# Writing out the hardware loop over batches of a decoder layer

### What does this kernel compute?

```python
x = layernorm(x + self_attention(x, wq, wk, wv))       # softmax over queries, triangular
q = (x @ Wq + bq)   # 32 x 56 x 128, split into 16 heads of 8
k = (ctx @ Wk + bk) # 32 x 1500 x 128
v = (ctx @ Wv + bv)
attn = softmax(clip(q @ k.T * 8**-0.5, -10000, 10000)) # over the 1500 keys
x = layernorm(x + (attn @ v) @ Wo + bo)
x = layernorm(x + moe(x, Wr, W1, W2))                  # 8 experts, top 2, capacity 560
```

### What was edited?

On all five engines (TensorE, VectorE, ScalarE, GpSimd and the queue that issues the DMAs), the 33 periods are written out one after another with constant batch numbers, in place of two, a loop and seven.

```diff
         def periods(eng, period):
 
-            for b in range(2):
-                period(b, b, 0)
-            with eng.Fori(0, 2) as i:
-                for j in range(2, 14):
-                    period(i * 12 + j, j % 2, i * 6 + j // 2)
-            for b in range(B - 6, B + 1):
+            for b in range(B + 1):
                 period(b, b % 2, b // 2)
```

### What does the profiler show before the change?

The page is one execution under the profiler, slowest core; times in us unless marked ns, Lnnn a source line. Parts: engine busy times, 40 slices in busy tenths (PEclk is TensorE's granted clock), DMA queues, the critical chain, the costliest instruction groups (busy, mean ns, idle before and its releaser), DMA issues.

```text
span 941.1 us, 28147 instructions
## 1 busy us (share of the span) xinstructions
PE 894.5 (95%) x10439; PEld 736.6 (78%) x10439; DVE 718.5 (76%) x1481; ACT 629.3 (67%) x1081; POOL 366.0 (39%) x351
## 2 busy tenths in 40 slices
PE   5789999999999997999999999999999899999995
PEld 4657787878888875877878888877887778999894
DVE  6667787777777774777777777777777767777997
ACT  3666777777777775777777777777775544545554
POOL 6553443333333332333333333333355431113992
PEclk8999999999999998999999999999999999999998
DMA  6559666655566666366655566666646001002331
GB/s 146 115 117 210 143 145 145 148 128 124 125 141 155 146 146 135 83 145 146 147 129 125 125 141 153 147 144 141 144 101 145 25 7 40 23 23 103 118 118 43
DMA packets 36547, 112.55 MB, mean 120 GB/s; under 512 B 8322, under 2 KB 18884, under 8 KB 36292
## 3 DMA queue, kind: packets, MB, share of 16 engines
q1 hardware_dynamic: 36404, 110.64, 51.8%
HBM read 32.23 MB, written 1.89 MB: 36 GB/s over the span
## 4 chain that ended last, share of the span: by engine, by line
PE 90%; DVE 5%; ACT 2%; issue 2%; POOL 0%; ACTq 0%; DVEq 0%
PE psum L1448 18%; PE psum L1633 18%; PE psum L1694 13%; PE psum L1455 9%; PE psum L1460 8%; PE psum L1698 4%; PE psum L1721 3%; PE psum L1722 3%; PE psum L1734 3%; PE psum L1723 3%; PE psum L1733 3%; PE psum L1735 3%; DVE arena L967 1%; DVE arena L906 1%; PE psum L1766 0%
## 5 line engine op out<-in xcount | busy, mean ns | idle before, releaser
L967 DVE TENSOR_REDUCE arena<-psum 128x1 f32<-128x500 f32 x672 | 435.7, 674 | 156.3 <-PE psum L1448 151.3
L778 ACT ACTIVATE arena<-psum 125x896 f32<-125x896 f32 x384 | 334.5, 916 | 127.1 <-PE psum L1633 66.7
L1448 PE MATMUL psum<-K_hi,Q_bd 128*128 128x500 f32 x672 | 286.8, 465 | 9.1 <-DVE arena L967 2.9
L552 POOL TENSOR_TENSOR arena<-arena,K_hi 128x500 fp32r<-128x500 f32 x96 | 119.8, 1248 | 382.8 <-ACT K_hi L710 382.8
L1633 PEld LDWEIGHTS psum<-Q_st,K_st 103*125 103x125 f32 x1536 | 211.0, 189 | 20.0 <-issue 6.7
L1633 PE MATMUL psum<-Q_st,K_st 103*125 103x224 f32 x1536 | 215.9, 274 | 6.0 <-issue 4.0
L1448 PEld LDWEIGHTS psum<-K_hi,Q_bd 128*128 128x128 f32 x672 | 123.2, 190 | 57.3 <-DVE arena L967 38.9
L1694 PE MATMUL psum<-arena 125*25 125x168 f32 x3072 | 159.5, 310 | 0.7 <-issue 0.6
L834 ACT ACTIVATE K_st<-psum 128x448 fp32r<-128x448 f32 x128 | 69.8, 545 | 79.4 <-PE psum L1723 77.9
L1698 PE MATMUL psum<-arena 125*9 125x56 f32 x3072 | 109.3, 214 | 0.0
L1455 PEld LDWEIGHTS psum<-WvA,arena 97*125 97x125 f32 x768 | 101.3, 191 | 4.1
(11 more groups left out here) (258 smaller groups left out, 1022.7 us busy)
## 6 DMA issues: line engine op xcount, KB each, us to landing
K_st<-K_hi SPq DMA_DIRECT2D x256, 187.5 KB, 4.9
K_st<-arena SPq DMA_DIRECT2D x128, 187.5 KB, 3.4
arena<-in_ctx SPq DMA_DIRECT2D x32, 562.5 KB, 7.2
arena<-gate_rows SPq DMA_DIRECT2D x8, 896.0 KB, 4.3
arena<-in_L_ffn_W SPq DMA_DIRECT2D x16, 256.0 KB, 3.2
arena<-OS_all SPq DMA_DIRECT2D x12, 168.0 KB, 6.9
x_rows<-x_all SPq DMA_DIRECT2D x1, 896.0 KB, 10.0
out<-x_all SPq DMA_DIRECT2D x4, 224.0 KB, 2.5
```

The costliest lines, as they stand in the source:

```text
L552: g.tensor_tensor(low.bitcast(F32R), low, K_hi[:, par, n * KB:n * KB + KB].bitcast(F32), ALU.subtract).then_inc(F["keys_low"], 1)
L778: a.activation(P2[c % NP].rearrange("p (n k) -> p n k", n=2), psum[0:CK, 2 + 2 * (c % 2):4 + 2 * (c % 2), 0:HQ // 2], ACT.Exp)\
L967: v.reduce_max(mx[:, par, n // NB, n % NB:n % NB + 1], bank_of(n)[:, 0:KB], AX.X).then_inc(F["piece_max_taken"], 1)
L1448: mm(bank_of(n)[:, 0:KB], Q_bd[:, par].rearrange("p h q -> p (h q)")[:, 128 * (n // NB):128 * (n // NB) + 128], K_hi[:, par, (n % NB) * KB ...
```

### What were the times without the change?

| what | value |
| --- | --- |
| time, median of 3 | 942.42 us (941.93 to 942.75) |
| profiled execution, its own time | 942.79 us |
| its span in the trace | 941.1 us |
| instructions | 28147 |
| mean granted clock of TensorE | 0.984 |
| TensorE busy | 894.5 us (95%) |
| VectorE busy | 718.5 us (76%) |
| ScalarE busy | 629.3 us (67%) |
| GpSimd busy | 366.0 us (39%) |
| chain that ended last | TensorE 90%, VectorE 5%, ScalarE 2%, issue 2% |
| DMA of instructions | 1.49 and 0.43 MB |

### What was predicted before the run?

TensorE was taken to bound the kernel, its chain broken only at the loop's one jump back: 942.42 - 8.92 = 933.5 us, plus 0.5 us for delays, gave 934.0 us, range 931.5 to 938.5 us.

### What happened to the run time?

The edit saved 1.0% of the run time.

The kernel takes 933.05 us (median of 4 runs, 932.85 to 935.39) against 942.59 us (4 runs, 941.93 to 945.17): ratio 0.9899, 95% interval 0.9875 to 0.9924. That is 9.5 us less.

What follows compares the result with a forecast made beforehand.

Steps and rivals of the forecast that it cites:

- The price of the turn: At TensorE's jump back between the loop's two turns: matmuls 29.96 us apart against 21.04 inside, so 8.92 us saved.
- Its split into 4.00 and 2.46 us without instructions and about 2.5 us of slow clock: Parts of the 8.92 us: TensorE waiting only for its instructions, then slow matmuls at 0.76 clock from 366.80 to 380.83 us.
- VectorE and ScalarE stop as well ... so the cost is counted once.: At the jump back, both wait for TensorE or their own jump in the same gap; no further cost added.
- The loop's exit costs nothing: Where the loop ends: the exit had no gap, so only one jump has a price.
- Constant operands give nothing: Periods already written out are no quicker, 21.86 us against 21.04 inside the loop; TensorE hides the register arithmetic.
- The strongest way to the other side: Straight-line code pays 0.82 us in each of 24 unrolled periods: 953.2 us; in one of three: 940.1 us; slower 0.03.
- the 0.82 us period: The period after the loop, already written out: 21.86 us against 21.04 inside.
- The 0.5 us reserve for such delays: Added to 933.5 us for delays like that of the period after the loop, which straight code may show a few times.

### Why was the prediction right?

The prediction was 934.0 us, between 931.5 and 938.5 us; measured were 933.05 us, with a ratio to before of 0.9899 (0.9875 to 0.9924). The main cause is the one jump back of the loop of two turns. Its body of twelve periods wasn't held by the engines, so TensorE and VectorE each stood still while the instructions at the loop's head were loaded again. Four kernels show it: with four turns of 6 periods, so three jumps, the kernel took 964.33 us, with one turn and no jump back 933.87 us, and with twelve turns of 2, whose short body was kept, 935.62 us in spite of eleven jumps (one execution); with only TensorE looping it took 942.46 us, the time of before. The instruction DMA says the same: with the short body TensorE's instruction queue started no packet from 152.5 to 622.8 us, while the loop of two turns moved six packets more than straight code (91 against 85, 0.1 MB).

- **The price of the turn, read as the period across it less a period inside: 29.96 - 21.04 = 8.92 us.** Right. Equal points of the two chains, from batch 2 to batch 30, are 8.72 us closer together after. The method works because TensorE was busy all the time on both sides of the gap, so nothing could make the lost time good.
- **Its split into 4.00 and 2.46 us without instructions and about 2.5 us of slow clock.** The branch itself lasted 4.22 us on TensorE's sequencer when taken and 79 ns when not. The Trainium skill, Runtime: NRT & Kernel Launch, section Instruction fetch mechanics, says that a taken branch whose target lies outside the window of two pages that the engine holds forces a DMA of the target's page before it can go on; by the two gaps and the instruction DMA (1.49 MB in the loop of two turns, 1.39 MB straight) this trace agrees. The slow part is the clock: the mean grant was 0.76 over the 14 us of the gap and is 1.00 over the same stretch after.
- **"VectorE and ScalarE stop as well ... so the cost is counted once."** True for the sum, but it hid the most useful fact. VectorE's jump is not a by-product of TensorE's: with TensorE alone written out the kernel took 945.62 us, 0.37% more than before (0.20 to 0.54%), and TensorE waited 8.9 us for VectorE, which had paused 4.2 and 5.0 us at its own jump. The two pauses lay on top of each other, each long enough by itself. With both written out and ScalarE, GpSimd and the DMA queue still looping it took 934.10 us. ScalarE's 3.1 us pause is mostly absorbed: by the chain the turn then costs 0.75 us.
- **The loop's exit costs nothing.** Right: a loop of one turn took 933.87 us against 933.05 us, with overlapping ranges.
- **Constant operands give nothing.** Right, and shown best by the twelve turns of 2 periods: register operands everywhere and eleven jumps together cost 2.6 us in its one execution, and only 0.9 us of that lies in the batches. The 2,243 instructions that went away were off the path. Periods of straight code are in fact slightly longer. Chain of waits before, then after, 440 to 530 us:

```profile
465.14 0.87 PE psum L1633 x8
...
528.20 0.87 PE psum L1633 x8
```

```profile
456.75 0.87 PE psum L1628 x8
...
519.89 0.87 PE psum L1628 x8
```

Three periods take 63.06 us before and 63.14 us after, so 0.03 us a period or 0.6 us over 24. It goes with TensorE's own code: the same three periods take 63.05 us with TensorE alone looping (466.39 to 529.44 us) and 63.14 us with TensorE alone written out (468.76 to 531.90 us). Why, no experiment shows.
- **The strongest way to the other side: straight code pays 0.82 us in each period, or in one of three.** It doesn't. Such a delay is a single pause now and then, in which TensorE waits for nothing that the profile shows, among its shortest matmuls. In straight code it was seen once at 0.54 us (372.02 to 393.61 us) and once at 0.2 us in 24 periods. The kernel before has it as well, in the 0.82 us period, 14 us behind the loop's exit, and once at 0.2 us inside the loop. That the pause is an instruction that arrives late is not shown. The row is TensorE's in the timeline of after:

```profile
380.27 0.21 PE L1693 MATMUL psum<-arena 125*9 125x56 f32 x1 [0.28 <-issue]
```

- **The 0.5 us reserve for such delays.** This term was on the wrong side of what was measured by 0.95 us, which is inside the spread of the runs (before 941.93 to 945.17 us). What it left out is that the kernel before has such delays too: from batch 2 to batch 30 they came to about 0.75 us after and to 1.0 us before. In the profiled pair two differences that the change did not make add up to as much: 1.75 us less from batch 30 to the last normalization, where the clock fell in one execution and not in the other, and 0.79 us more in the output DMA.

### What carries over to other kernels?

Look for the turns of a long hardware loop in the trace: compare the period across a turn with one inside it, on the engine that is never idle, and that difference is what writing the loop out gives. Unroll every engine that runs close to the critical one, not only the critical one; unrolling TensorE alone gave nothing here because VectorE's jump took over. Where code size matters, a short body does almost as well: two periods a turn were 2.6 us from straight code (one execution), while six a turn (964.33 us) were worse than twelve (943.05 us), since each of the three jumps reloads.

### What did the runs show of the hardware?

- A jump whose target isn't held costs the same 4 us or so on two unlike engines: 4.22 us of branch on TensorE, 4.0 us from branch to the next instruction on VectorE; ScalarE's took 2.5 us. A second pause follows a little later (2.46 us on TensorE, 5.03 us on VectorE with TensorE written out). In TensorE's first gap the DMA engines were fully busy with other transfers and this one (share 1.05 from 368 to 370 us, 248 GB/s). Whether the reload is quicker when they are idle wasn't tried.
- TensorE's instruction queue moved 1.39 MB straight and 0.56 MB with a loop body of 2 periods, so a period is an estimated (1.39 - 0.56) / 22 = 0.038 MB. A body of 0.08 MB was kept, one of 0.23 MB (6 periods) was not. That queue is TensorE's by these runs: it moved 1.39 MB wherever TensorE was straight and 1.49 MB wherever it looped twice, whatever the others did. The Trainium skill, Runtime: NRT & Kernel Launch, section Instruction fetch mechanics, gives TensorE 128 KiB (0.13 MB) of instruction memory; the two bodies lie on either side of it, and nothing finer was tried.
- The clock makes the same gap cost different amounts. Behind it the grant was 0.50 (1.2 GHz) from 372 to 376 us and 0.73 in the next 4 us in the profiled run of before. With only TensorE looping it was 0.50 for both and 0.86 in the 4 us after them, and the delay across the turn was 398.08 - 345.53 - 2 x 21.02 = 10.5 us, not 8.9 us, with nearly equal gaps (3.80 and 2.73 us against 4.00 and 2.46 us). Windows view of that kernel:

```profile
376.00:380.00 4.00, 4.00 (x19) 3.83 (x18) 2.08 (x4) 1.57 (x3) 0.00 (x0) 0.50 0.36 102
380.00:384.00 4.00, 4.00 (x17) 2.35 (x15) 2.67 (x6) 2.11 (x3) 0.90 (x1) 0.86 0.18 50
```
